# One gather in every second block fetched row by row from SyncE, in a recommender kernel

## The diff under test

In blocks 1, 3, 5 and 7 GpSimd leaves out one of its 52 gathers, the last: k = 12, second tile, second feature. SyncE fetches these 128 rows instead, with one transfer per row into a buffer of their own, `row_sb`, over about two blocks' time. It loads 16 row numbers at a time from SBUF into registers. VectorE copies the buffer to its place in `emb` in that block at k = 11, and counts that on `rows_copied`. The row numbers come as an input of their own, `cat_rows`, which ScalarE loads into a corner of `h1` that isn't used yet; VectorE turns them into rows of the table at the start. In blocks 0, 2, 4 and 6 the gather stays, on a semaphore of its own, `rows_gathered`; VectorE waits for it and passes it on through `rows_copied`, for which TensorE and ScalarE wait at k = 12 in all blocks. VectorE's loop over the blocks and GpSimd's now have a body of two blocks. The loads of the continuous features stand among the row transfers, after rows 32 and 96; W2's loads stand behind the last of them.

```diff
+ROWS_READ = 16
+COPY_AT = KT - 2
+CONT_AT = (P // 4, 3 * P // 4)
+ROWS_K, ROWS_J, ROWS_HALF = KT - 1, BT - 1, 1
...
-            with sp.Fori(1, BLOCKS) as b:
+            def cont_load(b):
                 sp.wait_ge(cont_used, b + EMPTY)
                 sp.dma_start(cont_sb[0:CONT, :], cont_t[:, ds(b * BC, BC)]).then_inc(cont_in, 16)
+            def fetch_rows(i, last=False):
+                for r0 in range(0, P, ROWS_READ):
+                    if r0 == CONT_AT[0]:
+                        cont_load(2 * i + 1)
+                    if r0 == CONT_AT[1] and not last:
+                        cont_load(2 * i + 2)
+                    _, rows = nc.values_load_multi_w_load_instructions(
+                        rows_idx[0:1, ds(i, 1), r0:r0 + ROWS_READ].rearrange("p a n -> p (a n)"),
...
+                    for j, row in enumerate(rows):
+                        p = r0 + j
+                        sp.dma_start(row_sb[p:p + 1, :], table[ds(row, 1), :]).then_inc(rows_landed, 16)
+            sp.wait_ge(rows_step, ROWS_STEPS)
+            fetch_rows(0)
+            with sp.Fori(1, BLOCKS // 2 - 1) as i:
+                sp.wait_ge(rows_copied, 2 * i + 1)
+                fetch_rows(i)
+            i = BLOCKS // 2 - 1
+            sp.wait_ge(rows_copied, 2 * i + 1)
+            fetch_rows(i, True)
             for k in range(C1):
                 sp.dma_start(w2raw[:, k, :], w2[k * P:(k + 1) * P, :]).then_inc(w2_in, 16)
...
+                            held = (k, j, half) == (ROWS_K, ROWS_J, ROWS_HALF)
+                            if held and rows_elsewhere:
+                                continue
                             nc.gpsimd.indirect_dma_start(
...
-                            ).then_inc(gathered[k], 16)
+                            ).then_inc(rows_gathered if held else gathered[k], 16)
...
-            with pool.Fori(1, BLOCKS) as b:
-                gather(b, AHEAD)
+            gather(1, AHEAD, True)
+            with pool.Fori(1, BLOCKS // 2) as i:
+                gather(2 * i, AHEAD)
+                gather(2 * i + 1, AHEAD, True)
...
-            def add_up(b, k):
+            def add_up(b, k, pair=None):
...
+                if k == ROWS_K and pair is not None:
+                    dve.wait_ge(rows_gathered, 16 * (pair + 1))
+                    dve.sem_inc(rows_copied, 1)
+                if k == ROWS_K:
+                    dve.wait_ge(rows_copied, b + 2)
...
+            def copy_rows(i):
+                dve.wait_ge(rows_landed, 16 * P * (i + 1))
+                at = ROWS_K * PAIR + ROWS_HALF * ROW
+                nc.vector.tensor_copy(emb[:, ROWS_J, at:at + ROW], row_sb[:, :]).then_inc(rows_copied, 1)
...
-                pe.wait_ge(gathered[k], 16 * 2 * BT * (b + 1))
+                pe.wait_ge(gathered[k], 16 * (2 * BT - (k == ROWS_K)) * (b + 1))
+                if k == ROWS_K:
+                    pe.wait_ge(rows_copied, b + 2)
```

More of the change, by code:

```diff
@@ L47 @@
 FM_STEPS = 7
+ROWS_READ = 16
+ROWS_STEPS = 4
+COPY_AT = KT - 2
+CONT_AT = (P // 4, 3 * P // 4)
+ROWS_K, ROWS_J, ROWS_HALF = KT - 1, BT - 1, 1
 ADDED_EARLY = 8
@@ L50, with build @@
 CROWS = CONT + 1
-def build(nc, table, cat, cont_t, cont_tab, cont_diag, w1, w2, b1_row, params, out):
+def build(nc, table, cat, cat_rows, cont_t, cont_tab, cont_diag, w1, w2, b1_row, params, out):
     f32, f32r = mybir.dt.float32, mybir.dt.float32r
@@ L108, in build @@
     bn1 = place("bn1", [P, 5, C1], f32)
+    row_sb = place("row_sb", [P, ROW], f32)
     kt_bytes = H1 * 4
@@ L126, in build @@
     out_shift = place("out_shift", [P, 1], f32)
+    rows_idx = h1[0:1, C1 - BLOCKS // 2:, BATCH - P:].bitcast(i32)
     raw = h1[:, :, :].rearrange("p c (s n) -> p (c s) n", n=H1)
@@ L157, in build @@
         slot_open = sem("slot_open")
+        rows_in, rows_step, rows_landed = sem("rows_in"), sem("rows_step"), sem("rows_landed")
+        rows_copied, rows_gathered = sem("rows_copied"), sem("rows_gathered")
         m_done, m_ready = sem("m_done"), sem("m_ready")
@@ L222, in _ @@
                 sp.dma_start(w1_sb[:, k, :], w1[k * P:(k + 1) * P, :]).then_inc(w1_in[k], 16)
-            with sp.Fori(1, BLOCKS) as b:
+            def cont_load(b):
                 sp.wait_ge(cont_used, b + EMPTY)
                 sp.dma_start(cont_sb[0:CONT, :], cont_t[:, ds(b * BC, BC)]).then_inc(cont_in, 16)
+            def fetch_rows(i, last=False):
[6 more added lines that the diff above has]
+                        rows_idx[0:1, ds(i, 1), r0:r0 + ROWS_READ].rearrange("p a n -> p (a n)"),
+                        engines=(mybir.EngineType.SP,), min_val=0, max_val=CAT * VOCAB - 1,
+                        skip_runtime_bounds_check_because="the vector engine clamps them")
+                    for j, row in enumerate(rows):
[9 more added lines that the diff above has]
+            fetch_rows(i, True)
             for k in range(C1):
@@ L241, in _, with gather @@
                                     base=0, pattern=[[-1, P]], channel_multiplier=1).then_inc(ident_made, 1)
-            def gather(b, ahead):
+            def gather(b, ahead, rows_elsewhere=False):
                 for k in range(KT):
@@ L268, in _ @@
             act.dma_start(par[:, :], params).then_inc(par_in, 16)
+            act.dma_start(rows_idx, cat_rows).then_inc(rows_in, 16)
             act.dma_start(m_sb[CONT:CROWS, :], b1_row).then_inc(b1_in, 16)
@@ L288, in square @@
             def square(b, k):
-                act.wait_ge(gathered[k], 16 * 2 * BT * (b + 1))
+                act.wait_ge(gathered[k], 16 * (2 * BT - (k == ROWS_K)) * (b + 1))
+                if k == ROWS_K:
+                    act.wait_ge(rows_copied, b + 2)
                 for j in range(BT):
@@ L446, in _ @@
             dve.sem_inc(summed, KT)
+            dve.sem_inc(rows_copied, EMPTY)
             nc.vector.memset(eps[:, :], EPS).then_inc(eps_ready, 1)
@@ L485, in _ @@
             dve.sem_inc(idx_ready, KT - SCRATCH_KT)
-            def add_up(b, k):
-                rows = emb[:, :, k * PAIR:(k + 1) * PAIR]
-                dve.wait_ge(gathered[k], 16 * 2 * BT * (b + 1))
+            dve.wait_ge(rows_in, 16)
+            x, w = rows_idx, x_sb[0:1, KT - BLOCKS // 2:, 0:P]
+            nc.vector.tensor_scalar(w, x, 0, VOCAB, ALU.is_lt, ALU.mult).then_inc(rows_step, 1)
+            dve.wait_ge(rows_step, 1)
+            nc.vector.tensor_tensor(w, w, x, ALU.add).then_inc(rows_step, 1)
+            dve.wait_ge(rows_step, 2)
+            nc.vector.tensor_scalar(w, w, 0, VOCAB - 1, ALU.max, ALU.min).then_inc(rows_step, 1)
+            dve.wait_ge(rows_step, 3)
+            nc.vector.tensor_scalar(x, w, (2 * ROWS_K + ROWS_HALF) * VOCAB, None, ALU.add).then_inc(rows_step, 1)
+            def add_up(b, k, pair=None):
+                rows = emb[:, :, k * PAIR:(k + 1) * PAIR]
+                dve.wait_ge(gathered[k], 16 * (2 * BT - (k == ROWS_K)) * (b + 1))
+                if k == ROWS_K and pair is not None:
[3 more added lines that the diff above has]
+                    dve.wait_ge(rows_copied, b + 2)
                 if k == 0:
@@ L539, in _, with whole_block @@
                 start_block(0, k)
-            with dve.Fori(0, BLOCKS - 1) as b:
+            def copy_rows(i):
+                dve.wait_ge(rows_landed, 16 * P * (i + 1))
+                at = ROWS_K * PAIR + ROWS_HALF * ROW
+                nc.vector.tensor_copy(emb[:, ROWS_J, at:at + ROW], row_sb[:, :]).then_inc(rows_copied, 1)
+            def whole_block(i, t):
+                b = 2 * i + t
                 for k in range(LEAD, KT):
-                    add_up(b, k)
+                    if k == COPY_AT and t:
+                        copy_rows(i)
+                    add_up(b, k, None if t else i)
                     stage_indices(k, (b + 1) * BT)
@@ L549, in _ @@
                         start_block(b + 1, NEXT_AT[m])
+            whole_block(0, 0)
+            whole_block(0, 1)
+            with dve.Fori(1, BLOCKS // 2 - 1) as i:
+                whole_block(i, 0)
+                whole_block(i, 1)
+            whole_block(BLOCKS // 2 - 1, 0)
             b = BLOCKS - 1
             for k in range(LEAD, KT):
+                if k == COPY_AT:
+                    copy_rows(BLOCKS // 2 - 1)
                 if k < ADDED_EARLY:
@@ L890 @@
     cat = np.ascontiguousarray(x["r_cat_feats"].reshape(TILES, P, CAT).transpose(1, 0, 2).reshape(P, TILES * CAT))
+    tiles = x["r_cat_feats"].reshape(TILES, P, CAT)
+    cat_rows = np.ascontiguousarray(tiles[BT + ROWS_J::2 * BT, :, 2 * ROWS_K + ROWS_HALF].reshape(1, BLOCKS // 2, P))
     cont_t = np.ascontiguousarray(x["r_cont_feats"].T)
@@ L898 @@
     arrays = {
-        "table": table.reshape(CAT * VOCAB, ROW), "cat": cat, "cont_t": cont_t, "cont_tab": cont_tab,
+        "table": table.reshape(CAT * VOCAB, ROW), "cat": cat, "cat_rows": cat_rows, "cont_t": cont_t, "cont_tab": cont_tab,
         "cont_diag": cont_diag.reshape(P, CONT_KT * CONT), "w1": x["W1"], "w2": x["W2"],
```

## The program it belongs to

```python
emb_cat = cat_t2[fidx, cat_feats]                      # 2048 x 26 x 64, gathered rows
emb_cont = cont_t2[None, :, :] * cont_feats[:, :, None]
E = jnp.concatenate([emb_cat, emb_cont], axis=1)
s = jnp.sum(E, axis=1)
fm_second = 0.5 * jnp.sum(s * s - jnp.sum(E * E, axis=1), axis=1)
deep = E.reshape(E.shape[0], -1)
h = jax.nn.relu(_batchnorm(deep @ W1 + b1, g1, be1))   # 2496 -> 1024
h = jax.nn.relu(_batchnorm(h @ W2 + b2, g2, be2))      # 1024 -> 512
out_pos = jax.nn.sigmoid(bias + fm_first + fm_second + (h @ W3 + b3)[:, 0])[:, None]
return jnp.concatenate([1.0 - out_pos, out_pos], axis=1)
```

## The kernel as it stood

| | us |
|---|---|
| median of three runs | 633.45 (632.93 to 634.24) |
| the profiled execution, its own time | 632.65 |
| its span, first to last instruction | 630.9 |
| GpSimd busy | 393.5 (62%), 416 gathers |
| TensorE matmuls busy | 558.8 (89%) |
| ScalarE busy | 212.4 (34%) |
| VectorE busy | 148.7 (24%) |
| TensorE's mean granted clock | 0.981 |

### One profiled run, no edit

How to read it: one execution, slowest core, us unless ns; L and a number is a source line. 1 busy time by engine, 2 the same in 40 slices (tenths; PEclk the granted TensorE clock), 3 DMA queues, 4 the chain that set the end, 5 groups by cost and what they waited for, 6 DMA issues and landing times.

```text
span 630.9 us, 8473 instructions
## 1 busy us (share of the span) xinstructions
PE 558.8 (89%) x2534; PEld 447.9 (71%) x2534; DVE 148.7 (24%) x465; ACT 212.4 (34%) x682; POOL 393.5 (62%) x423
## 2 busy tenths in 40 slices
PE   6999898789778977799779978998799999999998
PEld 1588786568666866687658766776678877888886
DVE  1111130013001201130013101311122204754365
ACT  1223132223222322232223222322223414998575
POOL 5777777777777777777777777777777771000000
PEclk9789999999999999998999899989998999999999
DMA  8953333334332333234323432374233331000000
GB/s 256 346 137 28 27 27 27 27 26 27 27 28 25 28 27 27 27 26 28 27 26 27 28 26 27 27 161 26 27 27 28 28 27 10 1 2 0 1 0 2
DMA packets 18139, 26.79 MB, mean 42 GB/s; under 512 B 7699, under 2 KB 7947, under 8 KB 18124
## 3 DMA queue, kind: packets, MB, share of 16 engines
q0 software_dynamic: 13312, 13.87, 28.1%
q1 hardware_dynamic: 4496, 12.66, 5.7%
q10 hardware_dynamic: 316, 0.07, 0.1%
HBM read 26.56 MB, written 0.02 MB: 42 GB/s over the span
## 4 chain that ended last, share of the span: by engine, by line
PE 45%; DMA 31%; issue 12%; POOL 5%; ACT 2%; DVE 2%; POOLq 1%; ACTq 0%; DVEq 0%; SPq 0%
DMA emb<-in_table,idx_now 31%; PE bank L744 20%; PE bank L819 14%; POOL emb L255 5%; PE bank L787 4%; PE bank L718 2%; PE bank L735 2%; ACT junk L293 2%; DVE idx_now L477 1%; PE bank L777 1%; DMA h<-in_w 1%; DVE bank L494 0%; PE bank L778 0%; ACT h L421 0%; POOLq L137 0%
## 5 line engine op out<-in xcount | busy, mean ns | idle before, releaser
L255 POOL DMA_INDIRECT emb<-in_table,idx_now x416 | 392.8, 944 | 129.7 <-issue 115.7
L744 PE MATMUL bank<-x_sb,w_sb 128*128 128x256 f32 x1664 | 384.3, 386 | 2.4 <-ACT x_sb L286 2.4
L744 PEld LDWEIGHTS bank<-x_sb,w_sb 128*128 128x128 f32 x1664 | 314.7, 194 | 44.3 <-ACT x_sb L286 3.6
L293 ACT ACTIVATE junk<-emb 128x128 bf16<-128x128 f32 x208 | 64.2, 309 | 253.3 <-DMA emb<-in_table,idx_now 241.0
L494 DVE TENSOR_TENSOR bank<-emb,bank 128x260 f32<-128x260 f32 x91 | 39.3, 432 | 318.8 <-DMA emb<-in_table,idx_now 318.8
L735 PE MATMUL bank<-ident,emb 128*128 128x128 f32 x208 | 43.9, 294 | 59.1 <-DMA emb<-in_table,idx_now 58.2
L735 PEld LDWEIGHTS bank<-ident,emb 128*128 128x128 f32 x208 | 23.2, 141 | 88.4 <-DMA emb<-in_table,idx_now 80.2
L286 ACT ACTIVATE x_sb<-bank 128x256 f32<-128x256 f32 x104 | 38.3, 369 | 65.4 <-PE bank L735 65.3
L819 PE MATMUL bank<-hhi,w2hi 128*128 128x512 f32 x128 | 50.8, 397 | 0.0
L819 PE MATMUL bank<-hhi,w2lo 128*128 128x512 f32 x128 | 50.4, 394 | 0.0
L819 PE MATMUL bank<-hlo,w2hi 128*128 128x512 f32 x128 | 39.0, 396 | 0.3 <-DVE hlo L613 0.3
(11 more groups left out here) (83 smaller groups left out, 171.6 us busy)
## 6 DMA issues: line engine op xcount, KB each, us to landing
emb<-in_table,idx_now POOLq DMA_INDIRECT x416, 3.3
w_sb<-in_w SPq DMA_DIRECT2D x13, 512.0 KB, 19.4
h<-in_w SPq DMA_DIRECT2D x6, 512.0 KB, 7.2
w2raw<-in_w SPq DMA_DIRECT2D x8, 256.0 KB, 5.4
h<-in_w SPq DMA_DIRECT2D x1, 256.0 KB, 12.7
idx_all<-in_cat SPq DMA_DIRECT2D x1, 182.0 KB, 2.5
cont_sb<-in_cont_t SPq DMA_DIRECT2D x8, 13.0 KB
diag<-in_cont_diag ACTq DMA_DIRECT2D x1, 45.5 KB, 2.1
```

Source lines behind the costliest of these rows:

```text
L255: nc.gpsimd.indirect_dma_start(out=emb[:, j, at:at + ROW], out_offset=None, in_=table, in_offset=bass.IndirectOffsetOnAxis(ap=idx_now[:, j ...
L293: nc.scalar.activation(junk[:, :], emb[:, j, k * PAIR + 1:k * PAIR + 1 + P], ACT.Square, accum_out=esq[:, ds(b * BT + j, 1), k]).then_inc( ...
L744: return nc.tensor.matmul(acc[c], w1_sb[:, k, c * P:(c + 1) * P], x_sb[:, k, :], start=False, stop=stop, skip_group_check=True)
```

## Expected

GpSimd's gather pitch of 1.248 us was taken to bound the kernel until block 6's last landing, then TensorE. The terms, -3.74 - 0.27 + 0.3 = -3.7 us, turn 633.45 into 629.7 us, range 628.6 to 633.0.

## On the chip

The edit saved 0.51% of the run time.

The changed kernel takes **629.96 us** (median of 6 runs, 629.23 to 631.46); the kernel before took 633.48 beside it on the same chip (6 runs, 632.83 to 634.24). The ratio is 0.9949 with an interval of 0.9939 to 0.9960: 3.5 us less, where 3.7 were forecast, and 0.26 us above the forecast time, well inside its range. The profiled execution took 630.01 us, of which 627.9 are its span (before: 630.9).

What follows compares the result with a forecast made beforehand.

Steps and rivals of the forecast that it cites:

- Removed, 3.74 and 0.27: GpSimd's left-out gathers: blocks 1, 3 and 5 save 3.74 us together, block 7's saves 0.27, together 4.01.
- Block 6's last landing, 3.7 us earlier: End of block 6's gathers: three gathers left out before it bring this landing 3.7 us forward.
- the added work at the start: VectorE's index operations and ScalarE's one load more at the start: covered by idle time and waits, nothing lost.
- the hop over VectorE in even blocks: TensorE's k = 12 hears of the landing from VectorE: 0.05 to 0.25 us, costing nothing to 0.1.
- A row, 0.58 us: SyncE's time for one fetched row, register load included: 0.58 us, between 0.49 and 0.70.
- W2's loads, 0.3 us lost at k = 2: Block 7: W2's later loads slow the landing of k = 2's gathers, costing 0.3 us (0 to 1.3).
- the early bound: Earliest end of the last fetch's rows, with W2's loads behind: 457, in a range of 457 to 477.
- The tipping point, 0.68 us a row: SyncE's last fetch: from 0.68 us a row on, W2 lands later than 485.6 and costs time.
- The rival's path: SyncE over 0.68 us a row: late W2 holds ScalarE, then everything; at 0.80, 640.7 us; slower time 0.14.
- The rows did not go one by one: Rival on SyncE's transfers: 128 rows landing singly take 179 us, odd blocks wait, 830 us; chance 0.02.
- GpSimd's pitch did not rise to 1.258: Rival on GpSimd: row traffic or longer program raises its pitch to 1.258, losing 4 us, 633; chance 0.05.
- The half-clock stretch: TensorE's halved clock in block 7: without it 0.2 us gained; another in the tail gives 631.4; chance 0.08.

Runs made afterwards that it cites:

- experiment 4: Changed kernel without block 7's fetch: block 7 gathers all its 52, W2's loads early again; 629.43 us, ratio 0.9947.
- experiment 5: Kernel before without block 7's last gather, nothing in its place; 632.77 against 633.00 us, ratio 0.9996.
- experiment 7: Changed kernel reading two row numbers at a time, not 16; 644.53 us, ratio 1.0181; with W2's loads ahead of the last 96 rows, 629.35 us.
- experiment 11: The kernel before run once more, unchanged, for its spans and a second trace; 633.06 us, ratio 1.0000.
- experiment 10: Against the kernel before, SyncE fetches one gather's rows for every block 1 to 6, W2 early, block 7 keeps its gathers; 627.15 us, ratio 0.9893.
- experiment 8: Kernel before plus 77 VectorE subtractions with both operands in SBUF; 649.74 us, ratio 1.0255.
- experiment 6: Changed kernel reading one row number from SBUF at a time, not 16; 691.25 us, ratio 1.0906.
- experiment 3: Changed kernel with W2's eight loads issued ahead of the last 96 rows; 629.33 us, ratio 0.9940.
- experiment 1: Changed kernel without SyncE's 512 rows and VectorE's four copies, the four gathers still left out; 630.05 us, ratio 0.9946.
- experiment 2: Changed kernel with all 416 gathers kept, rows still fetched but copied to a spare buffer; 633.59 us, ratio 1.0007.
- experiment 9: Kernel before plus 77 VectorE subtractions with the second operand in PSUM; 634.61 us, ratio 1.0005.

## Looking back

### Why the prediction was right, and where it was off

The mechanism held: GpSimd's pitch sets the time up to block 6's last landing, TensorE's own work, with two short waits, sets it from there, and SyncE's rows run beside both. The sum is confirmed to some 0.7 us either way (the ratio's interval is 2.5 to 3.9 us less), and that it came out within 0.26 is in part luck: its terms of 0.3 us and less are smaller than what the times can tell, and one of them, W2's loads, came out right for another reason than the one given.

- **Removed, 3.74 and 0.27.** Three gathers gave 0.9947 (experiment 4), and six ahead of block 6's last landing 6.8 us, about six pitches of 1.25. Block 7's alone gave 0.9996 (experiment 5), which is consistent with 0.27 and not with 1.25. At k = 12 the wait is gone, as forecast. Pricing block 7's gather by TensorE's wait and not by its pitch kept 1 us out of the sum that was not there to gain.
- **Block 6's last landing, 3.7 us earlier: it was 3.04.** This is the term of the sum that was most off. The gather began 3.36 earlier. Of the 0.39 missing, 0.21 is a later start (the second gather at 6.48, not 6.27), and 0.18 a pitch of 1.2489 in place of 1.2484 over 359 steps. The sum had the added work at the start at nothing; but the second gather begins at 6.36 to 6.69 in the nine traces with the change's start, and at 6.22 to 6.34 in the five with that of before. Which added piece does it was not tested. The landing took 3.66 and not 3.44 us, with W2's loads begun at 457.42; but in the four kernels with early W2 and this block 6 it took 3.28 to 3.62, so it need not be W2. And TensorE came 0.14 us after it and not 0.04, which is the hop over VectorE in even blocks, counted as nothing to 0.1.
- **A row, 0.58 us: it was 0.50.** The transfer was the term that was off: 0.225 us for one row against 0.311 for the continuous load, though b1's row of 4 KB had taken 0.304 on ScalarE. The register load of 1.19 us was near the 1.4 taken. By the Trainium skill, "Runtime: NRT & Kernel Launch", section "Instruction fetch mechanics" (some 200 ns a register, also in bulk; the same page describes these loads as loads from HBM), it would have been 3.2: this case's trace does not agree for its loads from SBUF, with 74 ns each for 16.
- **W2's loads, 0.3 us lost at k = 2: it was a wait of 0.30 at k = 0.** The faster rows brought them to 457.42 (the early bound) and not 465.2, onto block 7's first gathers. That the size came out right is luck: two errors cancelled. The forecast had landings raised by 1.5 us, to 4.8, with 1.1 us of room; here one of k = 0 took 7.39 us, where the same gather took 2.5 before; of that rise of 4.9 some 4.6 met no one, since TensorE had other work until 466.97. The 4.8 of the earlier trace rows was no upper bound either: in the second trace of the kernel before, the same loads raised a landing to 5.8.
- **What was not foreseen: 0.71 us on GpSimd in block 7,** the two held gathers. They delayed the last gather of k = 7 to 495.51 (2.64 earlier than before, from 3.36). TensorE, late by its own 0.30, was ready at 498.68 and waited for that landing until 498.84. So the two losses hide each other: by this trace, without the held gathers k = 7 starts 0.16 earlier, without the wait at k = 0 not at all, and without both some 0.46.
- **The tipping point, 0.68 us a row.** From experiment 7, W2 lands 10 us after the last row, which goes out 96 rows after the continuous load's end at 411.0; with 485.6 as its limit that is (485.6 - 10 - 411) / 96 = 0.67. The rival's path (W2, ScalarE, then everything) is the one that the run shows. At 0.80 it had 640.7, and it was 644.53 at 0.82, counted from 411.0: W2 landed at 499.4 and not 496.8, because TensorE's bias products, which the continuous load waits for, ended 1.5 us later than forecast (the load went out at 410.72, not 409.15), and 96 rows took 1.7 us more; the last landing was 0.6 us quicker. The other 1.2 us lie in the time without the late W2 (629.96, not 629.45) and between the profiled execution and its median.
- **The other rivals.** The rows did not go one by one (96 in 48 us). GpSimd's pitch did not rise to 1.258 by the row traffic. The half-clock stretch of the earlier trace rows stayed in this execution: the sixteen multiplies at 475.23 took 5.31 us again. It comes and goes without the change: the second trace of the kernel before (experiment 11) has none from 470 to 530 us, and its k = 7 still starts at 501.88, at a landing, as that at 501.52 did. That agrees with the prediction's reason why no more than 0.2 us hang on the stretch: k = 7 waits for its landing.
- **Span and time.** The span of the profiled executions fell by 3.0 us, their time by 2.64, the medians by 3.52. The profiled execution of before lay 0.8 under its median, that of the change at its median; so terms read from two single executions hold to some 0.8 us here. Some 0.35 us of the gain went into the time around the span; why is open (the kernel of experiment 4 has 1.6 us there, that of experiment 10 has 1.8).

### What to carry to other kernels

Price a saved instruction by the wait that it ends, stage by stage: the same gather was worth some 1.1 to 1.25 us up to block 6 (six of them gave 6.8) and too little to tell from nothing in block 7. When an idle queue takes over work, ask what is queued behind it: here the last fetch's rows were out 55 us ahead of their copy (457.4 against 512.4) and W2's loads, pushed behind them, were what a slower SyncE made late, and putting them first made the kernel indifferent to a row of 0.5 or 0.8 us. And if an idle engine can do a piece beside the bound, ask how many pieces fit: SyncE had time for one gather in each block from 1 to 6.

### What the runs showed of the hardware

- A VectorE operation on two SBUF operands holds a gather that starts while it runs: the gather's instruction grows by the rest of the operation less 0.127 us (in all 47 held cases of experiment 8, rest 0.31 to 0.63 us, growth 0.18 to 0.50). Where the two began within 0.04 us of each other (9 cases), the operation was the one prolonged, to 0.71 to 0.76 us from 0.69. With one operand in PSUM none of 58 was held. The Trainium skill, "SBUF — State Buffer", section "Who interferes with whom", says that a tensor-by-tensor operation with both inputs in SBUF contends with GpSimd's reads; the runs agree, and the gather reads its row numbers from SBUF. That these reads are what waits was not shown.
- A register load from SBUF on SyncE costs far less a register in bulk: 482 ns for one, 686 for two, 1186 for 16. A transfer of one row of 260 bytes is issued in 0.225 us (0.255 in experiments 6 and 7, with one and two row numbers at a time).
- GpSimd's pitch took two values in these traces: a median of 1.249 us in the traces of before, the change and experiments 3, 4, 5, 7 and 11, and 1.251 to 1.252 in those of experiments 1, 2, 6, 8, 9 and 10. Over 412 gathers that is 1.2 us. No run here shows the cause, or whether the value belongs to the kernel or to the execution: all but the kernel before have one trace each.
